# First image of a four-layer convolution kernel: interleaved row layout, quarter loads, and plane writes in channel groups

## What was changed

The partition of a row becomes 4 * channel + 2 * half + parity, on the host and in every plane write, whose sources are then every fourth partition; the matrix that averages the statistics over a group follows ("rows"). Image 0 is loaded in four parts, ahead of the filters. Its block 0 is staged from differences of the raw input, scaled by rstd when they become hi and lo; the norm pass, the GpSimd difference and three whole-tile memsets ahead of the statistics are gone or moved. The planes of block 0 are written for the upper half in channel groups of 4, 4, 8, 8 and 8, each waited for where its first body needs it. The lower half of block 0 is written in two parts (its first five rows, then the rest). Block 1 has a buffer of its own (HL1), is staged by GpSimd in pieces during the first bodies, and is written from body 10 on. The inputs of images 1 to 3 are loaded from body 16 to 27, and each image's arrival is waited for by itself.

```diff
+AREA1 = YH - BLOCK[0][1] + ZROWS
...
-EARLY = 8
+SEAM = 5
+CHUNKS = ((0, 4), (4, 8), (8, 16), (16, 24), (24, 32))
...
+        HL1 = sb("HL1", [P, TILES0 * AREA1 * ROW + 16], F16, s0)
...
+            if block == 0:
+                buf, at = HL, (kind * AREA + ZROWS) * ROW
+            else:
+                buf, at = HL1, kind * AREA1 * ROW
...
-            return 2 * CQ if b == 1 else (b - 1) * NQ * CQ
+            return (-15, 2 * CQ, NQ * CQ, 2 * NQ * CQ)[b]
...
@@ -389,19 +393,19 @@
 
         @block.sync
         def _(sp):
-            sp.dma_start(fws[:, :, :].rearrange("p g m -> p (g m)"), fw).then_inc(fw_in, 16)
-            for h in range(2):
-                part = slice(h * NPIX // 2, (h + 1) * NPIX // 2)
+            for h in range(4):
+                part = slice(h * NPIX // 4, (h + 1) * NPIX // 4)
                 sp.dma_start(X[:, part], xt[:, part]).then_inc(xt0_in[h], 16)
             sp.dma_start(cst[:, :], const).then_inc(const_in, 16)
...
+            sp.dma_start(fws[:, :, :].rearrange("p g m -> p (g m)"), fw).then_inc(fw_in, 16)
             sp.dma_start(wload[:, 0:CQ * UNITS * C], w1).then_inc(w1_in, 16)
 
-            def plane_out(b, block, kind, r, yh, c0, c1):
-
-                r0, r1 = BLOCK[block]
+            def plane_out(b, block, kind, r, yh, c0, c1, signal, a=0, z=None):
+
+                r0, r1 = BLOCK[block][0] + a, BLOCK[block][1] if z is None else BLOCK[block][0] + z
                 top = 3 + r if block == 0 and yh == 0 else 0
                 bottom = 4 - r if block == 1 and yh == 1 else 0
-                row = kind * AREA + (ZROWS if block == 0 else AREA - (r1 - r0)) - top
+                buf, row = (HL, kind * AREA + ZROWS + a - top) if block == 0 else (HL1, kind * AREA1)
                 rows = top + r1 - r0 + bottom
                 early = 3 if top and kind == 1 else 0
                 n = early + rows * ROW + (8 if bottom else 0)
@@ -412,17 +416,25 @@
                 else:
                     to = bass.AP(planes_d, (b * C + c0) * DPL * PLANE + ((kind - 1) * 2 + r) * COPIES * PLANE + first,
                                  [[DPL * PLANE, c1 - c0], [PLANE - 1, COPIES], [1, n]])
-                p0 = 64 * yh + 32 * r
-                src = HL[p0 + c0:p0 + c1, row * ROW - early:row * ROW - early + n]
-                sp.dma_start(to, src.unsqueeze(1).broadcast_to([c1 - c0, COPIES, n])).then_inc(planes_out[kind], 16)
-
-            def part_out(b, block, i):
-
-                plane_out(b, block, i // 2 % 3, i % 2, i // 6, 0, C)
-
-            def all_out(n):
-                for kind in range(3):
-                    sp.wait_ge(planes_out[kind], n)
+                src = buf[4 * c0 + 2 * yh + r:4 * c1:4, row * ROW - early:row * ROW - early + n]
+                sp.dma_start(to, src.unsqueeze(1).broadcast_to([c1 - c0, COPIES, n])).then_inc(signal, 16)
+
+            def seam(i, a, z, signal):
+
+                plane_out(0, 0, i // 2, i % 2, 1, 0, C, signal, a, z)
+
+            def half_planes(i, block, yh):
+
+                plane_out(0, block, i // 2, i % 2, yh, 0, C, half_out[2 * yh])
+
+            def chunk_out(n, i):
+
+                plane_out(0, 0, i // 2, i % 2, 0, CHUNKS[n][0], CHUNKS[n][1], first_out[n])
+
+            def all_out(b):
+                for block in range(2):
+                    for kind in range(3):
+                        sp.wait_ge(planes_out[block][kind], 16 * 4 * b)
 
             def kinds_out(b, body):
...
 
@@ -460,46 +472,50 @@
             def later_input(n):
 
                 sp.dma_start(X[:, NPIX + n * CHUNK:NPIX + (n + 1) * CHUNK],
-                             xt[:, NPIX + n * CHUNK:NPIX + (n + 1) * CHUNK]).then_inc(xt_in, 16)
+                             xt[:, NPIX + n * CHUNK:NPIX + (n + 1) * CHUNK]).then_inc(xt_in[n // NCH], 16)
 
             sp.wait_ge(zeros_set, 2)
-            for kind in range(3):
-                sp.wait_ge(first_staged, kind + 1)
-                for r in range(2):
-                    plane_out(0, 0, kind, r, 0, 0, EARLY)
-            all_out(16 * 2)
-            for cp in range(2):
-                patches(0, 0, cp, cp)
-            for kind in range(3):
-                for r in range(2):
-                    plane_out(0, 0, kind, r, 0, EARLY, C)
-            for cp in range(2, CQ):
-                if cp == 4:
-                    all_out(16 * 4)
-                patches(0, 0, cp, cp % 2)
-                if 4 <= cp < 10:
-                    part_out(0, 0, 6 + cp - 4)
-                if cp >= 4:
-                    later_input(2 * (cp - 4))
-                    later_input(2 * (cp - 4) + 1)
-                if cp == 13:
-                    sp.wait_ge(staged, staged_by(0, 1, 2))
-                if cp >= 13:
-                    part_out(0, 1, 2 * (cp - 13))
-                    part_out(0, 1, 2 * (cp - 13) + 1)
-            all_out(16 * (6 + 2))
-            for cp in range(CQ):
-                patches(0, 1, cp, cp % 2)
-                if cp < 6:
-                    part_out(0, 1, 6 + cp)
-                if cp == 8:
+            for i in range(6):
+                if i % 2 == 0:
+                    sp.wait_ge(first_staged, i // 2 + 1)
+                chunk_out(0, i)
+            sp.wait_ge(first_out[0], 16 * 6)
+            patches(0, 0, 0, 0)
+            for i in range(6):
+                chunk_out(1, i)
+            patches(0, 0, 1, 1)
+
+            READY = {2: first_out[1:2], 4: first_out[2:3], 8: first_out[3:4], 12: first_out[4:5],
+                     CQ: (half_out[0], half_out[3])}
+            REST = (20, 23, 26, 28, 29, 30)
+            for n in range(2, 2 * CQ):
+                for signal in READY.get(n, ()):
+                    sp.wait_ge(signal, 16 * 6)
+                patches(0, n // CQ, n % CQ, n % 2)
+                if 2 <= n < 4:
+                    for i in range(3 * (n - 2), 3 * (n - 1)):
+                        chunk_out(2, i)
+                elif 4 <= n < 10:
+                    for i in range(2):
+                        chunk_out(3 + (n - 4) // 3, (n - 4) % 3 * 2 + i)
+                elif 10 <= n < 16:
+                    if n % 2 == 0:
+                        sp.wait_ge(staged, staged_by(0, 1, (n - 10) // 2))
+                    half_planes(n - 10, 1, 0)
+                    seam(n - 10, 0, SEAM, half_out[3])
+                elif n < 28:
+                    later_input(2 * (n - 16))
+                    later_input(2 * (n - 16) + 1)
+                if n in REST:
+                    seam(REST.index(n), SEAM, BLOCK[0][1], half_out[1])
+                if n == CQ + 8:
                     sp.wait_ge(w1_split, 1)
                     sp.dma_start(wload[:, 0:K1 * P], lw).then_inc(lw_in, 16)
 
             for b in range(B):
 
                 if b == B - 1:
-                    all_out(kind_out(2 * B))
+                    all_out(b)
                     sp.wait_ge(lw_split, 1)
                     for cp in range(CQ):
                         patches(b, 0, cp, cp % 2)
@@ -507,10 +523,15 @@
                     for q in range(1, NQ):
                         group_patches(b, q)
                     continue
-                all_out(kind_out(2 * b + 2))
-                for q in range(2 if b == 0 else 0, NQ):
+                if b:
+                    all_out(b)
+                for q in range(0 if b else 2, NQ):
                     for cp in range(CQ):
+                        if b == 0 and cp == 0:
...
+                            sp.wait_ge(half_out[q - 1], 16 * 6)
                         patches(b, q, cp, cp % 2)
+                        if b == 0 and q == 2 and cp < 6:
+                            half_planes(cp, 1, 1)
                         kinds_out(b + 1, (b * NQ + q) * CQ + cp)
             for b in range(2, B):
...
             nc.gpsimd.memset(zero16[:, :], 0.0).then_inc(zeros_set, 1)
+            nc.gpsimd.memset(norm[:, :, 0], 0.0)
+            nc.gpsimd.memset(norm[:, :, W + 1], 0.0)
+            rows1 = HL1[:, 0:TILES0 * AREA1 * ROW].rearrange("p (r h w) -> p r h w", h=2, w=PADW)
+            link(nc.gpsimd.memset(rows1[:, :, :, 0:3], 0.0))
+            link(nc.gpsimd.memset(rows1[:, :, :, 3 + WR], 0.0))
+            link(nc.gpsimd.memset(HL1[:, 0:TILES0 * AREA1 * ROW].bitcast(F32).rearrange("p (k n) -> p k n", k=TILES0)
+                                  [:, :, (AREA1 - ZROWS) * ROW // 2:], 0.0))
             gp.wait_ge(fmax_ready, 1)
             nc.gpsimd.partition_all_reduce(fall[:, :], fmax[:, :], P, ABSMAX).then_inc(fall_ready, 1)
-            gp.wait_ge(first_norm, 1)
-            nc.gpsimd.tensor_tensor(diff1, pairs[:, :, 1:DWID, 0], pairs[:, :, 0:WR, 1],
-                                    ALU.subtract).then_inc(first_diff, 1)
             gp.wait_ge(wmax_ready, 1)
             nc.gpsimd.partition_all_reduce(wall[:, 0:1], wmax[:, 0:1], P, ABSMAX).then_inc(wall_ready, 1)
...
             gp.wait_ge(norm_ready, 2)
+            for signal in first_out + [half_out[1], half_out[3]]:
+                gp.wait_ge(signal, 16 * 6)
```

(133 more changed lines are left out.)

## The computation

```python
def _L0_conv_ref(x, filters, w1, b1):
    B, H, W = (4, 128, 128); pad = 15 // 2
    SO = filters.shape[0]                       # 24 filters, a real and an imaginary part each, 15x15
    xr = x.reshape(Bb * C, 1, Hh, Ww)
    kern = filters.reshape(SO * 2, 1, 15, 15)
    feat = jax.lax.conv_general_dilated(xr, kern, window_strides=(1, 1), padding=[(pad, pad), (pad, pad)], ...)
    feat = feat.reshape(Bb, C, SO, 2, Hh, Ww)
    mag = jnp.sqrt(feat[:, :, :, 0] ** 2 + feat[:, :, :, 1] ** 2)
    mag = jnp.swapaxes(mag, -1, -2).reshape(Bb, C * SO, Hh, Ww)
    y = jnp.einsum('oc,bchw->bohw', w1, mag) + b1[None, :, None, None]
    return (y - mean(y)) / jnp.sqrt(var(y) + 1e-05)       # over the pixels

def _gn(v, G=16, eps=1e-5):                     # 2 channels to a group
    g = v.reshape(B_, G, C_ // G, H_, W_)
    m = jnp.mean(g, axis=(2, 3, 4), keepdims=True)
    s = jnp.var(g, axis=(2, 3, 4), keepdims=True)
    return ((g - m) / jnp.sqrt(s + eps)).reshape(v.shape)

x = x + _L0_conv_ref(_gn(x), L0_conv_filters, L0_conv_w1, L0_conv_b1)
x = x + _L1_conv_ref(_gn(x), L1_conv_weight)          # 5x5 convolution
x = x + _L2_conv_ref(_gn(x), L2_conv_w1, L2_conv_b1, L2_conv_w2, L2_conv_b2)
x = x + _L3_conv_ref(_gn(x), L3_conv_weights1)
```

## Where the time went without the edit

| | |
|---|---|
| median of 3 runs | 2782.56 us (2776.37 to 2783.66) |
| the profiled execution's own time | 2780.03 us, span 2777.8 us, mean granted TensorE clock 0.981 |
| PE busy | 2598.4 us (94%), 73582 matmuls |
| DVE / ACT / POOL busy | 1923.5 (69%) / 1635.7 (59%) / 268.1 us (10%) |
| DMA | 535.97 MB, mean 193 GB/s |
| chain that ended last | PE 86%, DVE 7%, DMA 4% |
| first convolution matmul | starts at 56.64 us |

### One profiled run, no edit

The page is one execution under the profiler, slowest core; times in us unless marked ns, Lnnn a source line. Parts: engine busy times, 40 slices in busy tenths (PEclk is TensorE's granted clock), DMA queues, the critical chain, the costliest instruction groups (busy, mean ns, idle before and its releaser), DMA issues.

```text
span 2777.8 us, 165861 instructions
## 1 busy us (share of the span) xinstructions
PE 2598.4 (94%) x73582; PEld 1460.9 (53%) x73582; DVE 1923.5 (69%) x3515; ACT 1635.7 (59%) x2903; POOL 268.1 (10%) x183
## 2 busy tenths in 40 slices
PE   1889999999999999999999999999999799997969
PEld 0445545556565555555555555555555355543524
DVE  5557866776676676666676766767866677777874
ACT  1566767767777777777777777776767411120300
POOL 0000011111000000000000000001200031221020
PEclk9999999999999999999999999999999899999979
DMA  5999979998999999889999999988878220001304
GB/s 143 260 281 253 224 179 300 287 242 210 233 252 245 259 248 234 214 219 243 256 255 248 250 224 233 231 212 194 210 186 210 85 76 1 1 1 39 86 27 167
DMA packets 142540, 535.97 MB, mean 193 GB/s; under 512 B 15864, under 2 KB 15896, under 8 KB 140824
## 3 DMA queue, kind: packets, MB, share of 16 engines
q1 hardware_dynamic: 142488, 535.27, 74.0%
HBM read 467.44 MB, written 67.77 MB: 193 GB/s over the span
## 4 chain that ended last, share of the span: by engine, by line
PE 86%; DVE 7%; DMA 4%; issue 2%; ACT 1%; POOL 1%; SPq 0%; DVEq 0%; ACTq 0%
PE pc L1341 24%; PE pc L1326 21%; PE py L1369 11%; PE pc L1436 8%; PE pn L1356 8%; PE pw L1356 4%; PE pc L1519 3%; DMA patch<-planes_x 3%; PE pc L1554 2%; PE pw L1328 1%; PE pn L1328 1%; DMA patch<-planes_d 1%; DVE bst L823 1%; DVE X L1128 1%; PE py L1436 1%
## 5 line engine op out<-in xcount | busy, mean ns | idle before, releaser
L1341 PE MATMUL pc<-patch,fwx 64*32 64x512 f16 x24576 | 788.0, 380 | 21.3 <-issue 11.9
L936 DVE TENSOR_TENSOR sqr<-sqr,sqi 128x512 f32<-128x512 f32 x768 | 517.6, 705 | 417.2 <-ACT sqi L718 379.2
L1326 PE MATMUL pc<-patch,fwx 64*32 64x512 f16 x12288 | 728.0, 379 | 46.5 <-DMA patch<-planes_x 42.0
L1341 PEld LDWEIGHTS pc<-patch,fwx 64*32 64x32 f16 x24576 | 388.2, 92 | 322.3 <-issue 41.3
L1326 PEld LDWEIGHTS pc<-patch,fwx 64*32 64x32 f16 x12288 | 373.5, 91 | 348.0 <-issue 128.4
L944 DVE TENSOR_TENSOR mhl<-mag,mhl 128x512 f16<-128x512 f32 x768 | 536.1, 698 | 26.4
L727 ACT ACTIVATE mag<-sqr 128x512 f32<-128x512 f32 x768 | 484.1, 631 | 7.7 <-DVE sqr L936 7.1
L942 DVE CAST mhl<-mag 128x512 f16<-128x512 f32 x768 | 330.0, 430 | 213.2 <-ACT mag L727 210.6
L710 ACT ACTIVATE pc<-pc 128x512 f32<-128x512 f32 x512 | 298.0, 582 | 273.0 <-PE pn L1328 223.9
L1356 PE MATMUL pw<-patch,fwx 64*32 64x512 f16 x6144 | 438.4, 382 | 2.2 <-issue 2.2
L1356 PE MATMUL pn<-patch,fwx 64*32 64x512 f16 x6144 | 438.1, 382 | 0.0
(11 more groups left out here) (192 smaller groups left out, 2604.4 us busy)
## 6 DMA issues: line engine op xcount, KB each, us to landing
patch<-planes_d SPq DMA_DIRECT2D x512, 545.0 KB, 6.6
patch<-planes_x SPq DMA_DIRECT2D x256, 545.0 KB, 6.4
planes_d<-HL SPq DMA_DIRECT2D x16, 714.0 KB
HL<-basis SPq DMA_DIRECT2D x32, 256.0 KB, 2.6
out<-X SPq DMA_DIRECT2D x32, 256.0 KB, 2.0
X<-xt SPq DMA_DIRECT2D x24, 256.0 KB, 13.1
wload<-ibasis SPq DMA_DIRECT2D x6, 1024.0 KB, 8.3
planes_d<-HL SPq DMA_DIRECT2D x16, 374.0 KB
```

The costliest lines, as they stand in the source:

```text
L936: nc.vector.tensor_tensor(sqr[:, i, :], sqr[:, i, :], sqi[:, i, :], ALU.add).then_inc(power_done, 1)
L1326: nc.tensor.matmul(quadrant(re_bank[ri], half, img), fwx[rows, wt, 4 + 2 * kt + ri, :], moving, start=first, stop=kt == wt == 1)
L1341: last = nc.tensor.matmul(quadrant(bank, half, img), fwx[64 * t:64 * t + 64, wt, 2 * kt + ri, :], window(buf, img, t, half, h, 4 * kt + (0 ...
```

## Expected

TensorE, busy for 94% of the span, was taken to bound the kernel apart from short gaps. An earlier first matmul (19 us), less stall (5) and less reduced clock (2) sum to 26 us: 2756 us, between 2738 and 2774.

## Measured

New time over old: 0.9881, so faster.

The changed kernel took 2751.21 us (median; 2746.28 to 2752.47) against 2783.11 us before on the same chip. The ratio is 0.9881, with a 95% interval of 0.9863 to 0.9900: 32 us less. The profiled execution took 2746.28 us, with a span of 2744.3 us and the same mean granted clock as before, 0.981. PE is busy for 2597.1 us, as before (2598.4): nothing was saved in TensorE's work, only in its idle time.

A forecast was written before the change was run, and what follows sets the result against it.

The forecast's parts named there:

- Staging: Before the first matmul: without norm pass, early memsets and GpSimd difference in the chain, over near 20 us instead of 28.
- The first write: Block 0 planes, four channels at 50 GB/s: 12.5 us from about 17, first matmul near 37 instead of 56.6, 19 us gained.
- the spacing: Plane writes: if four spaced source partitions read at 25 GB/s, first write saves nothing, about 2795 us; chance of slower 0.06.
- The waits for patches behind the first matmul: The 29.7 us wait on the other 24 channels splits into smaller ones over 30 bodies; some 5 us less stall.
- The reduced clock: TensorE early in the kernel (0.74 from 80 to 100 us): about 2 us less time at a reduced clock.

## Looking back

### Why the prediction was right, and where its sum was not

The kernel got faster by 32 us where 26 were forecast, and the time lies well inside the forecast range. But the forecast had the wrong cause for most of it.

The main cause is the layout of the rows. The planes of a channel group are written from SBUF to DRAM before TensorE can start, and the rate of that write depended on which source partitions it reads, how many and how far apart, and not on the bytes alone. Four measurements show it: eight neighbouring partitions moved about 50 GB/s, four neighbouring ones some 25, four spaced ones (every fourth partition) 104 to 109, eight spaced ones 209 to 218. With the layout alone changed, everything else as before, the kernel took 2755.9 us against 2781.4 (ratio 0.9899, 0.9879 to 0.9918); with everything but the layout changed it took 2795.7 us (ratio 1.0049, 1.0031 to 1.0066). So the layout alone gave 26 of the 32 us, and without it the rest of the change lost 14. What the rest adds on top of the layout, 2755.9 to 2751.2 us, is not settled by the times, whose intervals overlap; by the spans of the profiled executions (2777.8 us before, 2756.6 with the layout alone, 2744.3 after) the layout gave 21 us and the rest 12. The traces show what it did there: the first matmul came 7 us earlier still (38.5 to 31.6 us), and the waits for patches behind it fell from 22.2 to 7.2 us.

The Trainium skill, page "SBUF — State Buffer", section "Door 1: The DMA port swizzle (why `[64,N]` ≈ `[32,N]`)", states that DMA bandwidth depends on how many of 16 ports the partitions reach, about 27 GB/s for each, with four partitions in a row on one port. By its table the four cases reach two, one, four and eight ports, an estimate of 54, 27, 109 and 218 GB/s. The traces agree: 50, 25, 104 to 109, 209 to 218.

Point by point:

- Staging, forecast to end near 20 us instead of 28: it ended at 21.8. Right, to 2 us. Taking differences from the raw input while the statistics are reduced, and dropping the normalising pass and the memsets from the path, did what was read from the chain of waits. How much each of these steps gave was not measured by itself.
- The first write, forecast at 12.5 us because it holds half the bytes "at the same 50 GB/s": this step failed. The rate doubled, and the transfers of the first group took 6 us in all, so the first matmul came at 31.6 us, not 37: 25 us gained, not 19. Of these, 18 came with the layout alone (38.5 us instead of 56.6) and the other 7 are about what the staging gained. (The forecast's own steps did not add up either: 12.5 us from about 17 end near 29.5, not near 32.) Nor was the smaller group the reason. With eight channels in the first group it started at 31.7 us and the kernel took 2746.5 us, the same. The prediction had kept a rate from rows in which the source partitions lay side by side, although the diff moved them apart; it named the spacing only as a danger, at 25 GB/s. That figure is what four neighbouring partitions gave, and the 2795 us forecast for that case is what the kernel took with the old layout put back (2795.7).
- The waits for patches behind the first matmul in the first 600 us, forecast to shrink by 5 us: they went from 24.1 us (19.7 on the even planes, 4.4 on the differences) to 7.2. A gain of 17 us; this term was mis-sized. Splitting and spreading the writes, which is what the forecast counted on, did not do it by itself, nor did the layout: with everything but the layout changed these waits were 31.1 us, with the layout alone 22.2. It took both. The third body (a body is one pair of channels in a quarter of the rows) shows it best: TensorE waited 10.1 us for its patches before, 11.9 with everything but the layout, 4.2 with the layout alone, and not at all with both.
- The reduced clock, forecast to give back 2 us: no gain shows. The granted clock from 80 to 100 us rose from 0.74 to 1.00, but from 200 to 360 us, where TensorE now waits more, it fell from 0.98 and 1.00 to 0.95 and 0.92. Over the first 600 us it is 0.98 in both kernels.
- A term was missing. The inputs of the later images are loaded from body 16 on and awaited image by image from body 18 on. VectorE waited for them three times, 21.8 us in all; ScalarE waited for VectorE, and TensorE's waits on ScalarE grew from 2.9 to 12.8 us. This came with the new order of transfers and not with the layout: the waits are 2.9 us with the layout alone and 13.4 with everything but the layout. With the inputs loaded two bodies earlier VectorE's waits vanished and TensorE's wait on ScalarE fell to 5.3 us, while its waits for patches rose from 10.8 to 14.1; the kernel then took 2742.8 us, which is not clear of 2751.2 us by the intervals.

With the measured sizes the sum is 25 + 17 - 10 = 32 us, which is what was measured. Two terms too small, one that gave nothing and one missing came out near the forecast: that the number was close is luck, and only the staging came as reasoned.

### What to carry to other kernels

When a transfer from SBUF moves few GB/s, look at which partitions it reads before cutting its bytes: a layout that spreads a small group over the partitions raised the rate four times here, where halving the group without it halved the rate too, so that the write took as long as before. A rate read from a trace holds only for the access pattern it was measured on. And when loads are spread out to make room, look for the first engine that waits for their last part: here VectorE's stall reached TensorE by way of ScalarE.

### What the runs showed of the hardware

- In these four cases the share of busy DMA engines went with the number of channels in a write, whatever the rate: four channels kept 0.2 to 0.3 of the engines busy at 25 and at 104 to 109 GB/s, eight kept 0.4 to 0.5 busy at 50 and at 209 to 218. So a busy DMA engine was no sign that it moved bytes at its best.
- Issuing took longer as well when the writes were slow. The four DMAs of the difference planes held SyncE's queue for 14.91 us before the change and for 14.45 us with the old layout put back, but for 2.95 us in the changed kernel and 3.22 us with the layout alone.
